# Two reorderings in a graph network kernel: who masks and who makes digit rows in the first stage, and when Init evacuates its messages

**Profile.** The page is one execution under the profiler, slowest core; times in us unless marked ns, Lnnn a source line. Parts: engine busy times, 40 slices in busy tenths (PEclk is TensorE's granted clock), DMA queues, the critical chain, the costliest instruction groups (busy, mean ns, idle before and its releaser), DMA issues. The chain is left out here.

```text
span 5477.5 us, 61557 instructions
## 1 busy us (share of the span) xinstructions
PE 4104.9 (75%) x15022; PEld 2299.1 (42%) x15022; DVE 3813.7 (70%) x7518; ACT 2751.2 (50%) x5325; POOL 3386.9 (62%) x3448
## 2 busy tenths in 40 slices
PE   8965448403444965647889999999999988995697
PEld 5632223101221434434556555655565545553343
DVE  8986663798665378876768777877787677762276
ACT  6852222212222246657878546854784477544433
POOL 8967777776777747773257744700570067677677
PEclk9976669756767988878999999999999999997799
DMA  6743237884111888876768646754675477874455
GB/s 213 267 161 100 96 106 260 293 290 135 46 46 45 286 269 263 262 210 190 233 215 261 201 140 210 255 188 138 220 251 182 135 241 245 265 222 143 140 177 162
DMA packets 628094, 1062.88 MB, mean 194 GB/s; under 512 B 105048, under 2 KB 258158, under 8 KB 627740
## 3 DMA queue, kind: packets, MB, share of 16 engines
q1 hardware_dynamic: 498972, 818.46, 46.2%
q0 software_dynamic: 100544, 163.41, 11.0%
q10 hardware_dynamic: 28224, 77.08, 3.6%
HBM read 599.34 MB, written 464.81 MB: 194 GB/s over the span
## 5 line engine op out<-in xcount | busy, mean ns | idle before, releaser
L1881 POOL DMA_INDIRECT G<-msg_tab,srow x784 | 739.8, 944 | 915.0 <-issue 810.6
L868 PE MATMUL l_ps<-cv_V,cv_cwi 128*128 128x448 f32 x896 | 473.3, 695 | 770.1 <-DVEq L855 770.1
L868 PEld LDWEIGHTS l_ps<-cv_V,cv_cwi 128*128 128x128 f32 x896 | 217.8, 250 | 1026.3 <-issue 535.6
L1275 POOL DMA_INDIRECT x_tab<-a_r,node_pos x392 | 379.6, 968 | 208.3 <-issue 116.1
L2142 DVE TENSOR_TENSOR agg<-r_psS,agg 128x128 f32 x980 | 280.7, 286 | 290.5 <-PE r_psS L1988 217.7
L737 POOL DMA_INDIRECT o_tab<-cv_ob,put_idx x392 | 387.8, 989 | 122.7 <-issue 118.2
L1962 PE MATMUL r_psR<-r_hin,whh 128*128 128x512 f32 x882 | 453.6, 596 | 1.0 <-ACT r_ohn L2061 1.0
L729 POOL DMA_INDIRECT cv_M<-h_tab,gat_src x392 | 373.7, 953 | 119.4 <-issue 119.4
L1913 PEld LDWEIGHTS r_psM<-wmsg,r_hnew 128*128 128x128 f32 x2744 | 361.4, 192 | 170.0 <-issue 140.3
L1988 PE MATMUL r_psS<-r_sel,G 128*128 128x128 f32 x1960 | 300.8, 302 | 130.3 <-DMA G<-msg_tab,srow 129.7
L1913 PE MATMUL r_psM<-wmsg,r_hnew 128*128 128x128 f32 x2744 | 363.8, 276 | 3.9 <-DVE r_hnew L2206 3.9
(11 more groups left out here) (294 smaller groups left out, 10785.4 us busy)
## 6 DMA issues: line engine op xcount, KB each, us to landing
r_hin<-ht_tab SPq DMA_DIRECT2D x441, 256.0 KB
msg_tab<-r_m SPq DMA_DIRECT2D x392, 256.0 KB
ht_tab<-r_hnew SPq DMA_DIRECT2D x343, 256.0 KB
o_tab<-o_blank SPq DMA_DIRECT2D x98, 512.0 KB, 5.0
st_h<-h_tab SPq DMA_DIRECT2D x98, 512.0 KB, 3.8
st_o<-o_tab SPq DMA_DIRECT2D x98, 512.0 KB, 4.9
r_oin<-ht_tab SPq DMA_DIRECT2D x161, 256.0 KB
i_x<-x_tab SPq DMA_DIRECT2D x49, 528.0 KB
```

Of the source, the lines that this page charges most:

```text
L868: ins = nc.tensor.matmul(psO[:, h, 0:HW], cwi[m][:], V[i % 2][m][:, HW * h:HW * (h + 1)], start=m == 0, stop=m == 3)
L1275: pool.indirect_dma_start(x2_tab, bass.IndirectOffsetOnAxis(ap=node_pos[:, j:j + 1], axis=0), rb[i % RR][:, t, :], None).then_inc(s_out[i ...
L1881: pool.indirect_dma_start(G[g % GR][:, q, :], None, msg_tab[s % 3], bass.IndirectOffsetOnAxis(ap=srow[:, j:j + 1], axis=0)).then_inc(s_g[g ...
```

**Starting point.**

| what | before |
|---|---|
| time, median of 3 runs | 5461.31 us (5457.45 to 5464.88) |
| the profiled execution: its time | 5479.31 us |
| the profiled execution: its span | 5477.5 us |
| TensorE busy | 4104.9 us (75%) |
| VectorE busy | 3813.7 us (70%) |
| GpSimd busy | 3386.9 us (62%) |
| ScalarE busy | 2751.2 us (50%) |
| mean granted TensorE clock | 0.876 of full speed |

**Computes.**

```python
h = jnp.maximum(_layernorm(x), 0.0)
x = x + L0(h, edge_index, ...)          # two sort_conv layers with batch norm
h = jnp.maximum(_layernorm(x), 0.0)
# L1, five times:
messages = h[col] @ W_msg.T + b_msg     # col: targets, row: sources of the edges
agg = segment_sum(messages, row, num_segments=num_nodes)
gi = agg @ W_ih.T + b_ih
gh = h @ W_hh.T + b_hh
r = sigmoid(i_r + h_r)
z = sigmoid(i_z + h_z)
n = tanh(i_n + r * h_n)
h = (1 - z) * n + z * h
```

**Change tried.** In the first stage the masking leaves VectorE. TensorE first puts minus one on all pairs that don't count (`notlater`), adds the pairs on top, now from the upper halves of the float32 one-hots read as bfloat16, and ScalarE evacuates with a Relu. GpSimd makes three of the four high-digit rows of a chunk, VectorE the fourth. In Init, VectorE's evacuation of the messages of step i-3 stands in front of `hidden` of step i-1.

```diff
+            notlater = sb("notlater", [P, EQ, P], BF16, c1)
...
-                    for q in range(EQ):
+                    for q in range(EQ - 1):
                         j = EQ * i + q
                         nc.gpsimd.tensor_scalar(hot_hi[:, i % HR, q, :], iota_w[:], hif[:, j:j + 1], None,
                                                 ALU.is_equal).then_inc(s_hot, 1)
...
-                def mask(i):
-
-                    dve.wait_ge(s_same, i + 1)
-                    if i >= 2:
-                        dve.wait_ge(s_look, EQ * (i - 1))
-                    nc.vector.tensor_tensor(same[:, i % 2], psE[:], later[:].unsqueeze(1).to_broadcast([P, EQ, P]),
-                                            ALU.mult).then_inc(s_mask, 1)
+                def fourth_of_high(i):
+                    if i >= HR:
+                        dve.wait_ge(s_red, EQ * (i - HR + 1))
+                    j = EQ * i + EQ - 1
+                    nc.vector.tensor_scalar(hot_hi[:, i % HR, EQ - 1, :], iota_w[:], hif[:, j:j + 1], None,
+                                            ALU.is_equal).then_inc(s_hot3, 1)
...
+                for q in range(EQ):
+                    st.mark(nc.vector.tensor_scalar(notlater[:, q, :], iota_w[:, 0:P], iota_p[:, 0:1], -1.0,
+                                                    ALU.is_le, ALU.mult))
...
-                mask(0)
+                for i in range(2):
+                    fourth_of_high(i)
...
-                        if q == 2 and i + 1 < NCH:
-                            mask(i + 1)
+                        if q == 2 and i + 2 < NCH:
+                            fourth_of_high(i + 2)
...
+                    hot = [hotT[:, i % 2, q, :].bitcast(BF16)[:, 1::2] for q in range(EQ)]
+                    nc.tensor.matmul(psE[:], identb[:], notlater[:], start=True, stop=False, skip_group_check=True)
                     for q in range(EQ):
-                        nc.tensor.matmul(psE[:, q, :], hotT[:, i % 2, q, :], hotT[:, i % 2, q, :], start=True, stop=True)
+                        nc.tensor.matmul(psE[:, q, :], hot[q], hot[q], start=False, stop=True, skip_group_check=True)
 
                     for q in range(0, EQ, 2):
-                        ins = nc.tensor.matmul(psX[:, q // 2, :], hotT[:, i % 2, q, :], hotT[:, i % 2, q + 1, :],
-                                               start=True, stop=True)
+                        ins = nc.tensor.matmul(psX[:, q // 2, :], hot[q], hot[q + 1], start=True, stop=True)
                     ins.then_inc(s_same, 1)
...
-                        pe.wait_ge(s_hot, j + 1)
+                        if j % EQ == EQ - 1:
+                            pe.wait_ge(s_hot3, i + 1)
+                        else:
+                            pe.wait_ge(s_hot, (EQ - 1) * i + j % EQ + 1)
...
+                    nc.scalar.activation(same[:, i % 2], psE[:], ACT.Relu).then_inc(s_mask, 1)
                     nc.scalar.activation(cross[:, i % 2], psX[:], ACT.Copy).then_inc(s_cross, 1)
...
                     if 2 <= i < HALF + 2:
                         update(i - 2)
+                    if i >= 3:
+                        next_messages(i - 3)
                     if 1 <= i <= HALF:
                         hidden(i - 1)
-                    if i >= 3:
-                        next_messages(i - 3)
```

More of the change, by code:

```diff
@@ L172, in build @@
         s_hot = sem("s1_hot")
+        s_hot3 = sem("s1_hot_fourth")
         s_hotT = sem("s1_hotT")
@@ L477, in counts @@
                     for j in (2 * r, 2 * r + 1):
-                        pe.wait_ge(s_hot, j + 1)
+                        if j % EQ == EQ - 1:
+                            pe.wait_ge(s_hot3, i + 1)
+                        else:
+                            pe.wait_ge(s_hot, (EQ - 1) * i + j % EQ + 1)
                         nc.tensor.matmul(psC[:], hot_lo[:, i % HR, j % EQ, :], hot_hi[:, i % HR, j % EQ, :], start=j == 0,
                                          stop=True, skip_group_check=True).then_inc(s_cnt, 1)
-                pe.wait_ge(s_dv, 10)
+                pe.wait_ge(s_dv, 14)
                 turned(0)
```

**Predicted.** The first stage's bound was to move from TensorE to ScalarE, and Init's to the chain tanh, states, gates, r. The sum was 5461 - 18 (Init) + 5 (first stage) = 5448 us, range 5436 to 5462.

**After the run.** The edit saved 0.62% of the run time.

The changed kernel took 5432.91 us (median of 4 runs, 5430.14 to 5434.91), the kernel before beside it 5463.1 us (4 runs): a ratio of 0.9938, 95% interval 0.9922 to 0.9955, so about 30 us less. That is faster, as forecast, but more so: the forecast range, 5436 to 5462 us, lies above it.

A forecast was written before the change was run, and what follows sets the result against it.

The forecast's parts named there:

- faster, as forecast: Whole kernel: 5448 us predicted; chances faster 0.57, within 0.2% 0.35, slower 0.08.
- 18 us won in Init: Init: moving the evacuation into VectorE's wait for r wins 22 us over 49 steps, of which 18 us are counted.
- 5 us lost in the first stage: First stage: new waits bring a chunk to 6.0 us, 49 x 0.1 = 5 us lost.
- Init's waits for the bank and for the store: Init: TensorE's 25.9 us for the messages' bank and ScalarE's 25.5 us for the states' store should mostly go, overlapping.
- 0.45 us a step: Init: about 0.45 us won per step until the next chain binds, 49 x 0.45 = 22 us, 18 us counted.
- the chain of tanh, states, gates and r: Init: this chain binds next, after about 0.45 us a step is won.
- the bound would pass from TensorE to ScalarE: First stage: ScalarE's turn becomes 5.9 us at best, TensorE needs about 5.1 us a chunk; the stage gains nothing.
- 0.6 was estimated: First stage: TensorE's pairs, with two-byte operands and one 512-column sum in front, take 0.6 us instead of 1.36 us.
- new waits: First stage: new waits, on no named engine, make a chunk 6.0 us, 5 us lost in all.
- the strongest way to a slower kernel: First stage: ScalarE's 0.6 us adds whole to 5.89 us a chunk, 29 us, ending near 5473 us; slower 0.08.

**Why the prediction was right in kind and wrong in the size of both its terms.**

The main cause of the measured gain is Init: with the evacuation of the messages moved in front of the operation on r and n, and nothing else, the kernel took 5443.51 us beside 5468.35 us, 25 of the 30 us (16 to 36 by the interval). Most of it comes through SyncE's program order. The message store goes out earlier, and with it the store of the states behind it, so ScalarE hardly waits any longer for a buffer whose store is still under way. A third buffer for the states, with the old order, took only the waits for that buffer away (25.5 us for its store and 3.0 us for the subtraction that reads it), and the kernel took 5453.45 us, 15 us less. The rest needs TensorE's bank to be free early too. The early bank without early stores won nothing: with SyncE's stores held back until the tanh, Init's steps took 272.0 us, as before (270.8 us), and the kernel 5475.24 us, though that edit held back the loads and the new states' store as well.

The forecast was 18 us won in Init and 5 us lost in the first stage, 5448 us. Both terms failed, and to the same side.

- That Init's waits for the bank and for the store would go, and that they overlap: right. ScalarE's wait for the store fell from 25.5 to 1.8 us, TensorE's for the bank from 25.9 us to nothing. They are two chains, one behind the other: with the store's wait taken away by a third buffer and the bank late as before, the steps took 246.7 us; with both gone, 234.6 us.
- That 0.45 us a step would be won, 22 us in 49 steps, of which 18 us were counted: too small, and this is the first step that failed. No row was given for the 0.45 us, and no reason for counting 18 of 22. The median step went from 5.35 to 4.84 us, 0.51 us, so the figure was near for an ordinary step. But 11 of the 48 steps before took 6.2 to 9.0 us, in most of which ScalarE waited 1.1 to 2.4 us for the store (one took 6.7 us from issue to release in place of 4.9 us); after the change none took more than 5.2 us. With them the mean step went from 5.64 to 4.89 us, 0.75 us. How many there are differs between executions: a second profile with the old order had 6 steps of 6.1 to 7.1 us and 263.0 us for all, where the first had 270.8 us. So the profiles give 0.5 to 0.75 us a step, and the timed runs 25 us in all.
- That the chain of tanh, states, gates and r would bind next: right, as ScalarE's own work. It has 0.17 us idle in a step of 4.84 us.
- That in the first stage the bound would pass from TensorE to ScalarE, at 5.9 us a chunk, and the stage gain nothing: right on the engine and on the chunk. The pairs fell from 1.36 to 0.74 us (0.6 was estimated), VectorE's fourth high-digit row cost 0.42 us, and the chunk stayed at 5.86 us, 5.89 before. ScalarE's added Relu of 0.58 us, 0.11 us of which overlaps the next instruction, took up the slack that it had.
- That new waits would make the chunk 6.0 us and cost 5 us in all: the second step that failed, and wrong in sign. No wait had been named for it. TensorE got one, 0.60 us a chunk, but ScalarE, which now sets the pace, hardly waits: the chunk took 5.86 us, 0.03 us under the old one, 1.5 us in 49 chunks. The next stage's gather starts about 5 us earlier, at 325.5 to 326.4 us with the new first stage and at 329.6 to 332.5 us without. The first lookup came at 14.5 to 15.1 us where it had come at 15.4 to 16.5 us, and from the first to the last it took 298.7 to 299.0 us, 301.9 to 304.1 before; some 2 us of that were not traced to an instruction. In the time, the first stage's part alone took 5463.97 us beside 5468.35 us, a ratio of 0.9993 (0.998 to 1.0006): a loss of 5 us is ruled out, a gain isn't shown.
- That ScalarE's 0.6 us would come whole on top of each chunk, the strongest way to a slower kernel: it didn't, for the same slack.

So 25 us were won where 18 were counted, and about 4 won, or nothing, where 5 were to be lost. Either term put right alone would have kept the sum in the range that began at 5436 us: 5461 - 25 + 5 = 5441 us, or 5461 - 18 - 4 = 5439 us. It took both to bring the time to 5432.9 us.

**What to carry to other kernels.**

What an instruction moved into a wait is worth isn't read from its own length (0.68 us here, on an engine that had to wait anyway) but from what hangs on it: where a queue issues in program order, look at what stands behind the transfer that it releases, and whose buffer that holds. Where waits come from transfers, take the pace from the first and the last of many steps, not from two steps of a timeline, as a few long ones can carry a good part of the cost: 11 of 48 here. Before work is handed to an engine that is off the critical path, add up its turn: here ScalarE's slack was about as long as the Relu that it got, and the stage's pace stayed where it was.

**What the runs showed of the hardware that was not expected.**

- The time of the same store, 256 KB, from issue to the release of the waiting engine was 4.9 us once and 6.7 us in the next step, and Init's steps with the old order took 270.8 us in one execution and 263.0 us in another. With the stores issued earlier the same bytes moved in the shorter time: between the first and the last step the DMA's busy share was 0.86 at 263 GB/s, where it had been 0.77 at 227 GB/s.
- The longest step before, 9.0 us, holds more than the store. ScalarE waited 2.43 us for it and TensorE 1.96 us for ScalarE; then TensorE's next two 512-column sums took 2.08 us, where they took 1.12 us in the step from 2610.4 us. Its granted clock was 0.72 between 2673 and 2679 us, and 1.00 in the 7 us on either side.
- VectorE's high-digit row had a median of 420 ns, GpSimd's row 1261 ns (1257 ns before), so in the steady part neither paid for the other. There the new row starts when GpSimd stands idle: GpSimd's rows ended at 208.40 us, VectorE's began at 208.61 us, and GpSimd waited for VectorE until 209.99 us. VectorE's first three rows, beside GpSimd's work, took 443, 740 and 611 ns. And in nearly every chunk one GpSimd row took 1.80 us, before and after the change: the one that began 0.02 us after VectorE's low-digit rows (205.37 and 205.35 us after the change), whose own 0.69 us stayed as they were.
- The Trainium skill ("SBUF — State Buffer", section "SBUF: two separate sides") says that VectorE and GpSimd share a port pair that one of them holds for a whole instruction, against some VectorE forms, those with two inputs from SBUF among them where GpSimd reads SBUF too. GpSimd's 1.80 us beside the low-digit rows, which have two inputs, agrees with that, but no run here took the two engines apart.
- TensorE's new waits in each chunk of the first stage don't show in its granted clock: between 30 and 290 us it was 0.98 and 0.99 in the two profiles with them, and 0.98 to 0.99 in the four without.
